# Pairing image p with image p + 16, and moving each pair in two transfers of 64 partitions

**Trace summary.** The page is one execution under the profiler, slowest core; times in us unless marked ns, Lnnn a source line. Parts: engine busy times, 40 slices in busy tenths (PEclk is TensorE's granted clock), DMA queues, the critical chain, the costliest instruction groups (busy, mean ns, idle before and its releaser), DMA issues. The chain is left out here.

```text
span 769.6 us, 21144 instructions
## 1 busy us (share of the span) xinstructions
PE 665.5 (86%) x8584; PEld 372.6 (48%) x8584; DVE 516.1 (67%) x997; ACT 480.4 (62%) x963; POOL 355.2 (46%) x441
## 2 busy tenths in 40 slices
PE   3785789999999999999999749999999988929964
PEld 2673355555555555555555422233333347816432
DVE  4797567777778787777787541577777798274046
ACT  3565356777777777777777538877778746626100
POOL 4587345787777778877777640021122122020000
PEclk9997599999999999999999979999999999979975
DMA  7240000000000000000000010001111110030059
GB/s 254 88 145 12 1 2 3 2 3 2 3 3 2 3 3 2 3 3 2 3 3 2 3 57 1 27 29 56 55 34 51 55 56 28 2 103 3 12 145 375
DMA packets 14952, 31.43 MB, mean 41 GB/s; under 512 B 6721, under 2 KB 8517, under 8 KB 14853
## 3 DMA queue, kind: packets, MB, share of 16 engines
q1 hardware_dynamic: 11824, 29.16, 11.1%
q10 hardware_dynamic: 2760, 0.66, 0.5%
q0 software_dynamic: 272, 0.27, 0.1%
HBM read 20.71 MB, written 9.37 MB: 39 GB/s over the span
## 5 line engine op out<-in xcount | busy, mean ns | idle before, releaser
L793 POOL TENSOR_TENSOR sc<-sc,mx 128x512 f32<-128x512 f32 x128 | 133.7, 1044 | 102.8 <-DVE mx L724 102.8
L721 DVE TENSOR_TENSOR sc<-s_ps,bias_tab 128x512 f32<-128x512 f32 x128 | 87.7, 685 | 53.0 <-PE s_ps L527 53.0
L1422 POOL TENSOR_TENSOR square<-xs 128x1024 f32<-128x1024 f32 x16 | 34.1, 2133 | 163.8 <-DVE xs L1165 163.8
L538 PE MATMUL t_ps<-consts,sc 128*128 128x128 f32 x512 | 84.4, 288 | 16.2 <-ACT pt L655 12.5
L538 PEld LDWEIGHTS t_ps<-consts,sc 128*128 128x128 f32 x512 | 54.2, 142 | 84.8 <-issue 47.5
L655 ACT ACTIVATE pt<-t_ps 128x512 f32<-128x512 f32 x128 | 75.7, 592 | 31.2 <-PE t_ps L538 30.1
L724 DVE TENSOR_REDUCE mx<-sc 128x8 f32<-128x512 f32 x128 | 87.8, 686 | 4.4
L1080 ACT ACTIVATE hs<-h_ps,fb1s 128x512 f32<-128x512 f32 x128 | 78.1, 689 | 17.7 <-PE h_ps L989 17.5
L527 PE MATMUL s_ps<-kx,qu 32*64 32x128 f32 x2048 | 72.3, 278 | 3.5 <-DVE kx L748 2.9
L989 PE MATMUL h_ps<-xs,fw 64*128 64x512 f32 x256 | 66.8, 633 | 1.4 <-ACT hs L1080 1.4
L527 PEld LDWEIGHTS s_ps<-kx,qu 32*64 32x64 f32 x2048 | 56.7, 134 | 14.9 <-issue 13.1
(11 more groups left out here) (207 smaller groups left out, 1298.6 us busy)
## 6 DMA issues: line engine op xcount, KB each, us to landing
raw<-in_x_dram SPq DMA_DIRECT2D x16, 512.0 KB, 4.8
xr<-in_x_dram SPq DMA_DIRECT2D x16, 512.0 KB, 3.4
out_dram<-x SPq DMA_DIRECT2D x16, 512.0 KB, 5.4
rec_scratch<-r SPq DMA_DIRECT2D x4, 224.0 KB, 2.4
w<-in_L_conv_W_dram SPq DMA_DIRECT2D x1, 784.0 KB
w<-in_L_conv_W_dram SPq DMA_DIRECT2D x1, 672.0 KB
xs<-rec_scratch SPq DMA_DIRECT2D x16, 28.0 KB
xs<-rec_scratch ACTq DMA_DIRECT2D x16, 28.0 KB
```

Of the source, the lines that this page charges most:

```text
L538: last = pe.transpose(t_ps[:, m], sc[n % KEPT][:, m].rearrange("c h k -> c (h k)"), ident)
L721: dve.tensor_tensor(sc[n % KEPT][:, :, :, :], s_ps[j][:, :, :, :], bias_tab[:, j, hp], ALU.add)\
L793: pool.tensor_tensor(v, v, mx[n % KEPT][:, :].unsqueeze(2).broadcast_to([128, 8, TOK]), ALU.subtract)\
```

**Starting point.**

| what | before |
|---|---|
| median of 3 runs (lowest, highest) | 772.42 us (771.42, 775.76) |
| the profiled execution: own time, span | 771.42 us, 769.6 us |
| busy: PE, DVE, ACT, POOL | 86%, 67%, 62%, 46% |
| loads of `x`, reloads, stores: 16 of 512 KB each; median issue to landing | 4.8, 3.4, 5.4 us |
| bytes of the SPq queue (q1) | 11824 packets, 29.16 MB, 11.1% of 16 engines |

**Task.**

```python
def reference(x, ...):
    x = x + _L0_conv_ref(_gn(x), ...)   # shifted-window attention (8x8 windows, 4 heads), LayerNorm, FFN with GELU, LayerNorm
    x = x + _L1_conv_ref(_gn(x), ...)   # per block of 8x8 pixels: scores, top 6 of 64, gather, two-layer MLP, project back
    return x

def _gn(v, G=32, eps=1e-05):            # mean and variance per image and group of W, C
    g = v.reshape(B_, H_, W_, G, C_ // G)
    m = jnp.mean(g, axis=(1, 2, 4), keepdims=True)
    s = jnp.var(g, axis=(1, 2, 4), keepdims=True)
    return ((g - m) / jnp.sqrt(s + eps)).reshape(v.shape)
```

**Change tried.** A pair is now image p and image p + 16. Its two images no longer lie side by side in memory, so each load, reload and store of a pair becomes two DMAs, one for partitions 0 to 63 and one for 64 to 127, of 256 KB each. The counts of the semaphores double. Nothing else is touched: the rows stay 4 KB each, and the compute instructions are the same.

```diff
-            x_pairs = x.rearrange("(p a) c h w -> (a c) p (h w)", a=2)
+            x_pairs = x.rearrange("(a p) c h w -> a c p (h w)", a=2)
...
             def x_arrives(eng, p):
-                eng.wait_ge(x_in[p % RING], 16 * (p // RING + 1))
+                eng.wait_ge(x_in[p % RING], 32 * (p // RING + 1))
...
                         after(sp, n1["second_half"], p - RING + 1)
-                        sp.dma_start(raw[:, p % RING], x_pairs[:, p]).then_inc(x_in[p % RING], 16)
+                        for a, (lo, hi) in enumerate(HALVES):
+                            sp.dma_start(raw[lo:hi, p % RING], x_pairs[a, :, p]).then_inc(x_in[p % RING], 16)
...
                     if j == 0:
-                        dve.wait_ge(x_back[p % 2], 16 * (p // 2 + 1))
+                        dve.wait_ge(x_back[p % 2], 32 * (p // 2 + 1))
...
                         after(sp, s["placed"], 2 * p - 2)
-                        sp.dma_start(xr[:, p % 2], x_pairs[:, p]).then_inc(x_back[p % 2], 16)
+                        for a, (lo, hi) in enumerate(HALVES):
+                            sp.dma_start(xr[lo:hi, p % 2], x_pairs[a, :, p]).then_inc(x_back[p % 2], 16)
...
-                    out_pairs = out.rearrange("(p a) c h w -> (a c) p (h w)", a=2)
+                    out_pairs = out.rearrange("(a p) c h w -> a c p (h w)", a=2)
...
                         sp.wait_ge(s["added"], 8 * (p // 4) + p % 4 + 5)
-                        sp.dma_start(out_pairs[:, p], x1[:, p]).then_inc(s["stored"], 16)
+                        for a, (lo, hi) in enumerate(HALVES):
+                            sp.dma_start(out_pairs[a, :, p], x1[lo:hi, p]).then_inc(s["stored"], 16)
...
-                    sp.wait_ge(s["stored"], 16 * PAIRS)
+                    sp.wait_ge(s["stored"], 32 * PAIRS)
```

**Effect.** Slower: a run takes 1.1% more time than it did.

The kernel with the change took 781.16 us (778.04 to 782.89, 5 runs), the kernel before 772.42 us (771.42 to 775.76, 5 runs). The ratio is 1.0114, 95% interval 1.009 to 1.0139: 8.7 us slower, outside noise. Slower was forecast, but at 791 us: 19 us were expected and 8.7 came. The profiled execution after the change took 780.39 us, with a span of 778.6 us.

What follows compares the result with a forecast made beforehand. The prediction took the kernel as bound by memory copies only at its two ends, with the last stores setting the end. It summed 772.4 + 16 (stores) + 3 (start) = 791 us, range 773 to 800.

Steps and rivals of the forecast that it cites:

- What bounds the kernel: Whole kernel: copies bind only at its two ends; last sixteen stores set the end (20.5 us), reload of x has slack.
- The term for the stores: Last stretch: 32 half stores running back to back, low and high halves alternating in one queue, cost 16 us more.
- a bound of 22: Last stretch: up to 22 us more if the 0.7 us extra of each of 32 half stores is not hidden.
- The rival: Stores at the end: DMA engines drift apart onto different halves, 410 GB/s holds, 773.5 us; "same" was given 0.17.
- The term for the start: First ring of half loads: backlog stretches by up to 11 us, the small weight sees part, 3 us; group norm absorbs the rest.

**Why the prediction was right in direction and wrong in size.**

**The cause.** The change made the kernel 8.7 us slower because each store of the output now reads only partitions 0 to 63 or only 64 to 127, and such transfers move fewer bytes a microsecond than transfers over both halves. The sixteen pairs (8.39 MB) went out at 283 GB/s instead of 410, 29.6 us for 20.5, and they end the kernel: from VectorE's last add to the end it was 16.1 us instead of 7.3. Three runs pin it down. Cutting the stores alone, with everything else as before, took 784.06 us against 773.86 us of the kernel before beside it. The same 32 stores of 64 partitions, read from partitions 32 to 95, ran at 400 GB/s and took 774.5 us against the same 773.86 us. Read always from partitions 0 to 63, they ran at 210 GB/s, half of 410, and took 792.43 us against 773.08 us. No run stored from the upper half alone.

**What bounds the kernel: right.** The prediction had the stores setting the end, and the middle untouched by the slower second load of `x`. The last add starts at 761.7 us in the profile before and at 761.8 us after.

**The term for the stores: mis-sized.** This is the step that failed. It gave the 32 half stores 16 us, 0.5 us each, out of a bound of 22, and they cost 9.1, or 0.28 us each. The bound came from loads of weights of 64 KB, 2.8 us onto 64 partitions and 2.1 us onto 128. These are times from issue to landing of single loads, two of the one kind (2.6 and 3.0 us) and one of the other, and they differ in their rows as well (1 KB and 256 B), so they do not tell what 64 partitions cost a store in a busy queue. The rate of the queue does: 410 GB/s with all partitions and 210 with the lower half alone, 20.5 and 40 us, and alternating halves came between, at 276 to 283. The prediction took the cost near its upper bound; the overlap of low and high halves, which it had in full only as its rival, took half of the possible cost away.

**The rival: half right.** It said that DMA engines drift apart, one on each half, so that 410 GB/s hold and the time is 773.5 us. Overlap is real: 283 GB/s is a third more than the 210 of one half alone. It is only partial: of the 4 KB packets of the stores 72% took 200 ns or less, as nearly all did before, and 18% took over 260 ns, as 95% did from the lower half alone. With the slow packets the engines would still have moved 331 GB/s (an estimate from the mean of 198 ns); the rest of the loss is that they were busy for only 0.86 of the time, which the rival did not have and whose reason stays open. That drift brings the overlap about is supported, not shown. When two pairs were stored in each transfer, all packets were slow in the first 2 us, at 207 GB/s, and 77% were fast from 753 us on, at 338 GB/s; but the trace does not say which engine moves which row.

**The term for the start: wrong.** It gave 3 us to a longer wait for the small weight behind the loads, and nothing measurable was lost. The loads did slow down, from 402 to 229 GB/s between 10 and 15 us. But at that rate a pair lands every 2.3 us, and group norm takes one about every 2.9 us (in the kernel before, its matmuls on the squares start at 17.0, 20.0 and 22.9 us), so the loads stay ahead; this part the prediction had right. The small weight came after 9.2 us, not after 9.9; in five profiled kernels with that code unchanged it came after 9.3 to 10.6 us. Why it did not come later behind slower loads is open. With both loads of `x`, and nothing else, cut in halves the kernel took 774.02 us against 773.08 us, ratio 1.0008 (0.9989 to 1.0026), which excludes 3 us.

**More issues and completions: not the cost.** 32 stores over all 128 partitions, each with half of the pixels, took 774.55 us, ratio 1.0013 (0.9995 to 1.0031). Nor is it the new distance of the two images in memory: halved stores with the old pairing ran at 276 GB/s, as slow as the new ones at 283.

**The page.** The Trainium skill, page "SBUF — State Buffer", section "Door 1: The DMA port swizzle", states that partitions 0 to 63 and 64 to 127 reach 8 of 16 ports each. These runs agree for the lower half: 210 GB/s from it, and 400 GB/s from 32 to 95, a range that by the page's map touches both kinds of port. The same page's section "Can I just issue two DMAs to hit both halves?" puts the gain of two such transfers, one per half, over one at 6%; by that the stores would have taken nearly twice their 20.5 us, and they took 29.6. A queue that alternates them gained 35% over the lower half alone (283 to 210), and the measurement decides.

**What to carry to other kernels.**

Where a queue of stores sets the end, keep each transfer on all 128 partitions; of the ranges of 64, only 32 to 95 was measured as nearly as fast. Splitting by columns (rows of 2 KB) was nearly free here, splitting at partition 64 was not. Price a busy queue by its rate in the windows, not by the issue-to-landing time of lone small transfers. A load that is slower but still ahead of what consumes it costs nothing: compare us per pair of both before giving it a term.

**What the runs showed of the hardware that was not expected.**

- Halved loads into SBUF ran at 229 to 243 GB/s with a DMA share of 1.04 to 1.06, halved stores out of it at 283 GB/s with a share of 0.86. Both alternate lower and upper halves. The packets differ: of those of 4 KB between 5 and 15 us, in the loads, 2% took 200 ns or less (89% before the change), in the stores 72%. So the loads hardly overlapped. Why, and why the engines idle between the stores, stays open.
- Larger alternating transfers were faster, not slower: 338 GB/s with 512 KB against 276 with 256 KB. Most of it is that the engines no longer idled (share 1.00 against 0.84); the mean packet hardly differed (193 and 198 ns).
- Issuing a transfer of 64 partitions took SyncE longer than one of 128. The shortest issue of a whole store was 332 ns, of a halved one 515 ns, of one over 128 partitions and half of the columns 362 ns; from the middle it was 592 ns. It cost little there, since the middle stores still ran at 400 GB/s.
